# A graph network's source sort, walk tables and first node stage: one pass, wider table loads, other lags

### Which function is being tuned?

```python
edge_index = jnp.stack([src, dst])
x = _layernorm(x + _L0_gnn_ref(x, W_neigh, b_neigh, src, dst), axis=-1)
x = _layernorm(x + _L1_gnn_ref(x, edge_index, W1, W2), axis=-1)
...
# L0: mean of the neighbours
neigh_sum = jax.ops.segment_sum(feat[src], dst, num_segments=N)
h_neigh = neigh_sum / jnp.maximum(deg, 1.0)[:, None]
h = jnp.concatenate([feat, h_neigh], axis=1)
return h @ W_neigh + b_neigh
...
# L1, with loops added to row and col, twice
h = jax.ops.segment_sum(norm[:, None] * x[col], row, num_segments=num_nodes)
xp = (1.0 - ALPHA) * h + ALPHA * x
return (1.0 - beta) * xp + beta * (xp @ W)
```

### Which lines change?

The source sort keeps only its pass by tile, fed straight from the input edges. The walk's table has 8 words of 16 bits for each batch of 6 steps: six with chunk and bank, and two that tell how far gathers and banks must be ahead of the batch; TensorE waits for these two once a batch and no more every three steps. A turn of the walk's loops has three batches with three sets of one-hot matrices, where it had two. In the first node stage the degree's sums move from VectorE to GpSimd, two reciprocals become one of eight values, a copy of one of them moves to ScalarE, only ScalarE and GpSimd's last step wait for the store, and the lags change.

```diff
--- before.py
+++ after.py
@@ -48,10 +48,11 @@
 FAR = 65536.0
 TILE = 2 * P
 TILES = NPAD // TILE
+RING, HOTS = 8, 3
 STEPB = 6
-STEPS = -(-(TILES + J - 1) // (2 * STEPB)) * 2 * STEPB
+WORDS = STEPB + 2
+STEPS = -(-(TILES + J - 1) // (HOTS * STEPB)) * HOTS * STEPB
 BATCHES = STEPS // STEPB
-RING, HOTS = 8, 2
 EQ = EPAD // TILE
 EV, FED = 4, 10
 TILE_TURN = 40
@@ -698,7 +699,7 @@
         return stack.enter_context(nc.sbuf_tensor(f"{name}_{n}", shape, dt))
 
     e.other_i, e.krel = sb("other_i", [P, J], I32), sb("krel", [P, STEPS])
-    e.table, e.close = sb("table", [1, BATCHES, STEPB], I32), sb("close", [1, TILES], U16)
+    e.table, e.close = sb("table", [1, BATCHES, WORDS], U16), sb("close", [1, TILES], U16)
     with Phase(nc, name + "w") as ph:
         pay, key_i = ph.sb("pay", [EQ, TILE, words]), ph.sb("key_i", [EQ, TILE], I32)
         high_i, low_i = ph.sb("high_i", [EQ, TILE], I32), ph.sb("low_i", [EQ, TILE], I32)
@@ -707,7 +708,6 @@
         begun, opened = ph.sb("begun", [EQ, 2, STEPS], BF16), ph.sb("opened", [EQ, 2, TILES], BF16)
         chosen, tile_off = ph.sb("chosen", [EQ, 2, STEPS], BF16), ph.sb("tile_off", [P, STEPS])
         chunk_i, tile_i = ph.sb("chunk_i", [1, BATCHES, STEPB], I32), ph.sb("tile_i", [1, BATCHES, STEPB], I32)
-        tile_s = ph.sb("tile_s", [1, STEPS], I32)
         bank_i, four_i = ph.sb("bank_i", [1, BATCHES, STEPB], I32), ph.sb("four_i", [1, BATCHES, STEPB], I32)
         begun_ps, opened_ps = ph.ps("begun_ps", [P, 512]), ph.ps("opened_ps", [P, 512])
         high_ps, low_ps, other_ps = ph.ps("high_ps", [P, 512]), ph.ps("low_ps", [P, 512]), ph.ps("other_ps", [P, 2, TILE])
@@ -751,13 +751,11 @@
                 flat = [a[:, :, :].rearrange("o b k -> o (b k)") for a in (chunk_i, tile_i)]
                 link(dve.tensor_scalar(flat[0], begun_ps[0:1, 0:STEPS], -1.0, None, ALU.add))
                 link(dve.tensor_scalar(flat[1], tile_off[0:1, :], -1.0, None, ALU.mult))
-                word = [a[:, :, :].rearrange("o b k -> o (b k)") for a in (e.table, bank_i, four_i)]
-                link(dve.tensor_scalar(word[1], flat[1], RING - 1, 24, ALU.bitwise_and, ALU.logical_shift_left))
-                link(dve.tensor_scalar(word[2], flat[0], 2, 8, ALU.logical_shift_right, ALU.logical_shift_left))
-                link(dve.tensor_scalar(tile_s[:, :], flat[1], 16, None, ALU.logical_shift_left))
-                link(dve.tensor_tensor(word[0], flat[0], word[1], ALU.bitwise_or))
-                link(dve.tensor_tensor(tile_s[:, :], tile_s[:, :], word[2], ALU.bitwise_or))
-                link(dve.tensor_tensor(word[0], word[0], tile_s[:, :], ALU.bitwise_or))
+                link(dve.tensor_scalar(bank_i[:, :, :], tile_i[:, :, :], RING - 1, 8, ALU.bitwise_and, ALU.logical_shift_left))
+                link(dve.tensor_scalar(four_i[:, :, :], chunk_i[:, :, :], 2, None, ALU.logical_shift_right))
+                dve.tensor_tensor(e.table[:, :, 0:STEPB], chunk_i[:, :, :], bank_i[:, :, :], ALU.add)
+                dve.tensor_scalar(e.table[:, :, STEPB], four_i[:, :, STEPB - 1], 1.0, None, ALU.add)
+                dve.tensor_scalar(e.table[:, :, STEPB + 1], tile_i[:, :, STEPB - 1], 1.0, None, ALU.add)
                 dve.scalar_tensor_tensor(e.close[:, :], opened_ps[0:1, 0:TILES], float(HOTS * STEPB - 1),
                                          keep.from_one[0:1, 0:TILES], ALU.add, ALU.add)
                 dve.wait_ge(keyed, 1)
@@ -843,16 +841,14 @@
                     for s in range(HOTS):
                         why = "walk_tables counts steps, chunks and tiles"
                         _, word = nc.values_load_multi_w_load_instructions(
-                            flat[0:1, bass.ds(turn * (HOTS * STEPB) + s * STEPB, STEPB)], engines=[mybir.EngineType.PE],
-                            min_val=0, max_val=RING << 24, skip_runtime_bounds_check_because=why)
+                            flat[0:1, bass.ds(turn * (HOTS * WORDS) + s * WORDS, WORDS)], engines=[mybir.EngineType.PE],
+                            min_val=0, max_val=RING << 8, skip_runtime_bounds_check_because=why)
                         pe.wait_ge(hot_ready, turn * HOTS + s + 1)
+                        pe.wait_ge(ready, word[STEPB])
+                        pe.wait_ge(begun, word[STEPB + 1])
                         for k in range(STEPB):
-                            if k % (STEPB // 2) == 0:
-                                until = word[k + STEPB // 2 - 1]
-                                pe.wait_ge(ready, ((until >> 8) & 255) + 1)
-                                pe.wait_ge(begun, ((until >> 16) & 255) + 1)
                             chunk = nc.s_assert_within(word[k] & 255, 0, J - 1, skip_runtime_bounds_check_because=why)
-                            to = nc.s_assert_within(word[k] >> 24, 0, RING - 1, skip_runtime_bounds_check_because=why)
+                            to = nc.s_assert_within(word[k] >> 8, 0, RING - 1, skip_runtime_bounds_check_because=why)
                             for h in range(2):
                                 ins = pe.matmul(bank[:, bass.ds(to * 512 + h * width, summed)], hot[:, s, k, h * P:(h + 1) * P],
                                                 rows[:, bass.ds(chunk, 1), 0:summed], start=False, stop=False, skip_group_check=True)
@@ -1187,13 +1183,14 @@
 
 
 
-    with Phase(nc, "n0", freed="turned added stored y_ready x1_ready sums_ready") as ph:
+    with Phase(nc, "n0", freed="turned added stored y_ready x1_ready sums_ready meaned inverted") as ph:
         wa, wb, b, b_rest = ph.sb("wa", [P, D]), ph.sb("wb", [P, D]), ph.sb("b", [1, D]), ph.sb("b_rest", [1, D])
         bias_part, bias_parts = [ph.sb(f"bias_part{i}", [1, D], BF16) for i in range(3)], ph.sb("bias_parts", [3, GB, D], BF16)
         xs, ag = ph.sb("xs", [P, SLOT, GB, D]), ph.sb("ag", [P, SLOT, GB, ROW])
-        shift, q, part = ph.sb("shift", [P, SLOT, GB]), ph.sb("q", [P, SLOT, GB]), ph.sb("part", [P, SLOT, GB])
-        some = ph.sb("some", [P, SLOT, GB])
-        meaned, mean_steps = slot_sems(ph, "meaned"), ph.sem("mean_steps")
+        shift, q, part = ph.sb("shift", [P, SLOT, GB]), ph.sb("q", [P, SLOT, 2, GB]), ph.sb("part", [P, SLOT, GB])
+        rq, ninths = ph.sb("rq", [P, SLOT, 2, GB]), ph.sb("ninths", [P, GB])
+        counted, mixed, meaned, inverted = (slot_sems(ph, n) for n in ("counted", "mixed", "meaned", "inverted"))
+        mean_steps, pool_step = ph.sem("mean_steps"), ph.sem("pool_step")
         o = ph.sb("o", [P, SLOT, GB, ROW])
         xt, at = ph.sb("xt", [P, SLOT, GB, P]), ph.sb("at", [P, SLOT, GB, P])
         stats, mv, rstd = ph.sb("stats", [P, SLOT, GB, 6]), ph.sb("mv", [P, SLOT, GB, 2]), ph.sb("rstd", [P, SLOT, GB])
@@ -1224,20 +1221,26 @@
                     used = sp.snap(turn + 1)
                     for s in range(SLOT):
 
-                        sp.wait_ge(added[s], used)
                         sp.wait_ge(turned[s], used)
                         sp.dma_start(xs[:, s], block_rows(x, turn, s)).then_inc(x_in[s], 16)
                         sp.dma_start(ag[:, s], block_rows(agg, turn, s)).then_inc(ag_in[s], 16)
 
             @block.gpsimd
             def _(pool):
-                pool.wait_ge(cleared, 1)
+                pool.wait_ge(cleared, 2)
 
                 def degree(turn, s):
 
-                    done(pool, meaned, turn, s)
-                    free(pool, stored, turn, s, 16)
-                    pool.tensor_tensor(o[:, s, :, D + 1], part[:, s, :], q[:, s, :], ALU.mult).then_inc(added[s], 1)
+                    st = Steps(pool, pool_step, turn * SLOT + s, 1)
+                    done(pool, ag_in, turn, s, 16)
+                    free(pool, sums_ready, turn, s)
+                    free(pool, meaned, turn, s)
+                    free(pool, added, turn, s)
+                    pool.tensor_tensor(q[:, s, 0, :], ag[:, s, :, D], keep.ones[:, 0:GB], ALU.add).then_inc(counted[s], 1)
+                    done(pool, counted, turn, s)
+                    st(pool.tensor_tensor(part[:, s, :], q[:, s, 0, :], ninths[:, :], ALU.mult))
+                    st.wait()
+                    pool.tensor_tensor(part[:, s, :], part[:, s, :], keep.ones[:, 0:GB], ALU.add).then_inc(mixed[s], 1)
 
                 def deviation(turn, s):
                     st = Steps(pool, norm_step, turn * SLOT + s, 2)
@@ -1248,7 +1251,13 @@
                     st.wait()
                     pool.tensor_tensor(shift[:, s, :], shift[:, s, :], keep.minus_one[:, :], ALU.mult).then_inc(rstd_ready[s], 1)
 
-                pipeline(pool, (3, deviation), (1, degree))
+                def factor(turn, s):
+
+                    done(pool, mixed, turn, s)
+                    free(pool, stored, turn, s, 16)
+                    pool.tensor_tensor(o[:, s, :, D + 1], part[:, s, :], q[:, s, 0, :], ALU.mult).then_inc(added[s], 1)
+
+                pipeline(pool, (0, degree), (3, deviation), (3, factor))
 
             @block.tensor
             def _(pe):
@@ -1276,16 +1285,18 @@
```

(37 more changed lines are left out.)

### What did one profiled run look like?

One profiled execution on the slowest core, in us unless ns is written; L12 is line 12 of the kernel. 1 busy time (PEld: TensorE's weight loads), 2 busy tenths in 40 slices (PEclk: granted clock), 3 DMA queues, 4 the chain that ended last, 5 costly groups with the idle time before them and its releaser, 6 DMA issues. The chain is left out here.

```text
span 8924.3 us, 108047 instructions
## 1 busy us (share of the span) xinstructions
PE 3789.1 (42%) x19377; PEld 2696.2 (30%) x19378; DVE 4050.4 (45%) x16754; ACT 2341.7 (26%) x6078; POOL 4432.7 (50%) x5747
## 2 busy tenths in 40 slices
PE   4442166761551655366668577771000674000000
PEld 2232155651541554233322255550000563000000
DVE  4443023540220248444465588881023795004488
ACT  0000033550440457322222356551000232000133
POOL 3545600337016013444425466666657445665788
PEclk7665588995885887688888788885555898555555
DMA  1000122442442446311100233331101674110355
GB/s 18 2 1 23 52 70 98 165 152 65 120 126 61 131 153 210 110 33 33 32 12 28 62 102 103 103 104 33 24 23 37 213 252 149 25 25 30 109 201 186
DMA packets 553278, 775.83 MB, mean 87 GB/s; under 512 B 105829, under 2 KB 290595, under 8 KB 552756
## 3 DMA queue, kind: packets, MB, share of 16 engines
q1 hardware_dynamic: 364166, 462.62, 16.4%
q10 hardware_dynamic: 100944, 187.81, 6.0%
q0 software_dynamic: 88000, 123.85, 5.3%
HBM read 474.20 MB, written 308.39 MB: 88 GB/s over the span
## 5 line engine op out<-in xcount | busy, mean ns | idle before, releaser
L335 POOL DMA_INDIRECT by_src<-s_pay_s,s_place_i x392 | 377.2, 962 | 374.7 <-DVE s_pay_s L292 261.9
L1593 POOL DMA_INDIRECT lg_rows<-x,lg_get_s x392 | 372.3, 950 | 139.0 <-issue 118.7
L857 PE MATMUL e1a_bank<-y_rows,e1a_hot 128*128 x1584 | 277.0, 331 | 358.4 <-issue 243.1
L857 PE MATMUL e1b_bank<-y_rows,e1b_hot 128*128 x1584 | 273.3, 328 | 360.5 <-issue 226.3
L857 PE MATMUL e_bank<-x_rows,e_hot 128*128 x1584 | 275.7, 331 | 354.4 <-issue 251.0
L324 PE MATMUL s_run_ps<-s_onehot,ident_h 128*128 128x256 f16 (+1 forms) x1568 | 277.8, 356 | 334.1 <-issue 125.8
L816 POOL DMA_INDIRECT y_rows<-m,s_other_i x196 | 188.4, 961 | 452.8 <-issue 448.6
L1389 POOL TENSOR_TENSOR n_rstd<-n_mv,minus_half 128x4 f32<-128x4 f32 x100 | 101.4, 1014 | 615.3 <-DVE n_mv L1486 615.3
L1617 PE MATMUL lg_z_ps<-gat_wl,lg_tr 128*128 128x512 f32 x392 | 249.7, 723 | 270.9 <-DVE lg_at L1674 155.2
L857 PEld LDWEIGHTS e1a_bank<-y_rows,e1a_hot 128*128 128x128 f32 x1584 | 243.4, 228 | 392.2 <-issue 392.0
L857 PEld LDWEIGHTS e_bank<-x_rows,e_hot 128*128 128x128 f32 x1584 | 242.6, 225 | 387.8 <-issue 387.8
(11 more groups left out here) (481 smaller groups left out, 13843.5 us busy)
## 6 DMA issues: line engine op xcount, KB each, us to landing
n_ag<-agg_dst SPq DMA_DIRECT2D x300, 264.0 KB
n_xs<-x SPq DMA_DIRECT2D x300, 256.0 KB, 3.1
h<-n_ho ACTq DMA_DIRECT2D x200, 264.0 KB, 2.6
n_hs<-h SPq DMA_DIRECT2D x200, 264.0 KB
agg_dst<-e_ev SPq DMA_DIRECT2D x200, 132.0 KB
y<-n_o ACTq DMA_DIRECT2D x100, 264.0 KB
e1a_fed<-y SPq DMA_DIRECT2D x200, 132.0 KB
m<-e1a_ev SPq DMA_DIRECT2D x200, 132.0 KB
```

What stands on the lines that cost most here:

```text
L335: pool.indirect_dma_start(out=target, out_offset=bass.IndirectOffsetOnAxis(ap=place_i[:, s, k:k + 1], axis=0), in_=pay_s[:, s, k, :], in_o ...
L857: ins = pe.matmul(bank[:, bass.ds(to * 512 + h * width, summed)], hot[:, s, k, h * P:(h + 1) * P], rows[:, bass.ds(chunk, 1), 0:summed], s ...
L1593: pool.indirect_dma_start(out=rows[:, s, k, i, :], out_offset=None, in_=x, in_offset=bass.IndirectOffsetOnAxis(ap=get_s[:, s, i, k:k + 1], ...
```

### How fast was the old version?

| | |
|---|---|
| median of 3 runs | 8930.65 us (8922.08 to 8932.45) |
| the profiled execution's own time, its span | 8926.03 us, 8924.3 us |
| first and second sort pass by source | 39 to 430 us, 430 to 801 us |
| walk tables | 801 to 842 us |
| walk e0, GpSimd's gathers in it | 842 to 1476 us, 843 to about 1100 us |
| first node stage | 1476 to 1992 us, 516 us: PE busy 363.4, DVE 261.8, ACT 258.8, POOL 155.9 us |
| walks e1a and e1b | 1992 to 2641 us, 2641 to 3280 us |
| table loads of two successive batches in e0, during the gathers | begin at 972.9 and 1031.1 us, 58.2 us apart |
| turns of two batches in e0, from 1201.8 to 1296.1 us | 8 turns, 11.8 us each |
| TensorE's idle time ahead of a batch in e0 after the gathers | 1.28 to 2.21 us |

### Did it help?

Run time went down by 5.0%.

| | before | after |
|---|---|---|
| median | 8926.86 us (8914.26 to 8932.45, 8 runs) | 8479.33 us (8474.35 to 8489.44, 8 runs) |
| span of the profiled execution | 8924.3 us | 8479.8 us |
| ratio, 95% interval | | 0.9502 [0.9491, 0.9512] |

The change takes 447.5 us off. The forecast was 8395 us with a range from 8325 to 8455: the direction was right, but 84 us of the forecast gain did not come. Two executions, one of the kernel before (9032.48 us) and one of the last experiment (19408.53 us), ran at a granted clock of 0.606 and 0.182 where the others had about 0.71, and no ratio here counts them, nor does the 8413.28 us of the last experiment.

What follows compares the result with a forecast made beforehand. Savings count in full since the three places run one after another on one core; TensorE's instruction stream paces the walks. Sort 390, walks 110 and node stage 35 sum to 535, so 8395 us, range 8325 to 8455.

Steps and rivals of the forecast that it cites:

- The main cause: Source sort: one of two passes goes, the surviving one keeps its 196 scatters; 390 us less.
- the step that failed: Three walks: TensorE's instruction stream sets the pace, so dropping 12 unpacking operations a batch saves 110 us.
- one batch more in the same time: Walks while GpSimd gathers: a batch takes about 46 us for 58, so one more fits, 7 us a walk.
- The first node stage: Store wait of 1.99 us a block goes, a new VectorE-GpSimd loop takes 4.5 us for 4.8: 35 us over 100 blocks.
- The strongest way to lose the gain: Walks' bank wait meets ScalarE's clearing, 2.2 us 198 times, 436 us; node loop 1.4 us longer: about 8930 us, no chance given.
- the named ends of the node stage: Ends of the forecast range for the first node stage: a gain of 0 or 80 us.

Runs made afterwards that it cites:

- the last experiment: Changed kernel with VectorE's mean one block later (lag 1 for 0) in the first node stage: 8413.28 us, ratio 0.9467 to the kernel before.
- e0: Not a run: the walk between the walk tables and the first node stage, 635.1 us in the kernel before and 626.2 us in the changed kernel.

### Why was the prediction right in direction and wrong in size?

**The main cause.** One sort pass by source in place of two is 389 of the 447 us. With that pass alone taken out of the kernel before, the time fell by 397 us (8498.8 us for 8895.35, ratio 0.9556), and the walks by source over the edges, now sorted only by tile, took 638.8 and 640.1 us for 641.6 and 641.1. The prediction put this term at 390 us, the distance between the starts of the two passes, and it came out at 388.8. It could be read that well because the pass that stays does the same work as before, 196 scatters of 0.96 us each: the second pass took 374.6 us, and the one that is left takes 376.7.

**The walks: the step that failed.** A walk multiplies 66 batches of six steps, each after a load of its table words into TensorE's registers; the first six fall into the time in which GpSimd gathers the rows. The forecast was 30 us a walk after the gathers, 7 us during them, 110 us for three; measured were 8.9, 13.1 and 13.9 us, 36 in all: 74 us short, most of what the forecast missed by. It argued that TensorE's instruction stream sets the pace after the gathers, and that 12 unpacking operations fewer give about 0.5 us a batch. The first half is right, the price was wrong twice.

The register operations were priced by their duration of 36 ns, 12 of them at 0.43 us, or by the gap of 0.41 us that they leave in mid-batch. But the sequencer starts one only every 0.1 us, and it does so ahead of the batch too. In the kernel before, the six operations ahead of a batch:

```profile
L852 PEldq ALU_OP  x3: 36/36/36, 1233.1 to 1233.3; - x3
```

```profile
L853 PEldq ALU_OP  x3: 36/36/36, 1233.4 to 1233.6; - x3
```

Six in 0.6 us, twice a batch: the 12 were worth 1.2 us and not 0.5.

The second error outweighs it. The sum had no term for the table load, as if it stayed the same, and the load went from 1.26 to 2.22 us on the mean in walk e0. Its time lies wholly in the stream: 1.2 us less and 0.96 us more leave about 0.2 us, and 0.14 were measured (5.90 to 5.76 us a batch). The cause is the width of the words and not their number: with the same eight words in 32 bits, and two masks added, the load took 0.73 us, the batch 4.32 us, and the time was 8187 us, 265 us under the 8452 us that the changed kernel would take on that chip. With six packed 32-bit words and one unpacking a batch the load took 1.32 us and a batch 5.32.

Four loads measured after the gathers of walk e0 stand side by side: eight words of 16 bits, with 16 bytes from one batch to the next, 2.22 us; six of 32 bits, 24 bytes apart, 1.3 us; six of 32 bits, 32 bytes apart, 0.86 us; eight of 32 bits, 32 bytes apart, 0.72 us. The second and the third show the place of the words at work as well: the kernel before with its words moved from 24 to 32 bytes apart gained 64 us. The place does not explain the 16-bit loads, though the step between batches grew with the width in that run: in the changed kernel the loads of even and of odd batches, 16 bytes apart, took 2.27 and 2.19 us on the median, and none after the gathers of walk e0 took less than 1.97. Why the chip reads them so is not shown.

The Trainium skill, page "Runtime: NRT & Kernel Launch", section "Instruction fetch mechanics", gives about 200 ns a register for TENSOR_LOAD, the instruction of these loads, where it speaks of those that the runtime puts ahead of a kernel. By that a load of eight words would take about 1.6 us (an estimate by that page); for these loads from a table in SBUF the measured 2.22 and 0.72 us lie on either side of it, and the measurement decides.

During the gathers the forecast was one batch more in the same time, with batches of 46 us for 58: 1.0 us for each of the 12 operations, which the 0.70 us that it quotes does not give. Their starts lie 1.40 us apart on the mean. The batches after the first did get that much faster at once, 38 and 41 us for 56 and 56 in e0, but the later ones got slower, 61, 66 and 57 for 58, 54 and 35: there the multiplications came one by one, some 2 us apart. Batch 6, counted from 0, began 276 to 277 us after the walk's start for 278 to 279, 1.4 to 2.1 us earlier in the three walks and not 7. With turns of two batches, with six words and with eight 32-bit words it began after 276 us too. So what is taken from TensorE's stream in these 276 us buys nearly nothing. What fixes that moment stays open: it comes 28 to 31 us after the start of GpSimd's last gather, and the slowing of TensorE's instructions ends with it. The length of the turn is not the cause, since turns of two batches slowed in the same way.

The Trainium skill, page "Runtime: NRT & Kernel Launch", section "Instruction fetch mechanics", says that a sequencer fetches its instructions through a DMA queue of its own. Whether these fetches are what waits behind the gathers no run here shows; the profile before has 168 packets in its two queues of the kind "instruction" in the whole execution, about as many as the 162 late register operations of one walk's gathers, so it is not one fetch for each.

**The first node stage.** The forecast saw the loop that the change removes (VectorE waiting 1.99 us a block for the store) and the one that it makes, VectorE and GpSimd in lockstep: degree, mean, sums, deviation, factor, next degree. It sized that at 4.5 us a block for 4.8 and took 35 us for 100 blocks, though 0.3 us a block make 30; it is 4.71 us for 4.83, and 16.6 us in all. The part from the reciprocal to the end of the factor was well read: 4.35 us before, 4.25 us now (1301.04 to 1305.29 us). The rest of the loop is the next degree, 0.20 us, and two hand-overs that have no term in the sum: 0.17 us of idle time on GpSimd between factor and degree, and 0.09 us from the degree's end to the reciprocal. Together that is 4.71 us. That the lockstep is what set it is shown by the mean moved one block later: VectorE's 198 us of waiting for the degree went, and the stage fell from 497.6 to 471.0 us. It stopped there at 4.42 us a block; that a loop through TensorE and ScalarE holds it there is read from the waits and not shown by a run.

**The other side.** The strongest way to lose the gain was that waiting for the banks of a whole batch at its start costs 2.2 us each time, 436 us, with 140 us more in the node stage; added to the 8395 us that makes 8971 us and not the 8930 that the prediction names. It did not happen: the three walks got 36 us shorter, and with eight 32-bit words, where the load took 0.73 us, the gap ahead of a batch fell to 1.1 to 1.4 us, with the same waits once a batch.

**The range.** It went from 8325 to 8455 us, which is the sum with the walks at 180 and at 50 us alone; with the named ends of the node stage as well, 80 and 0 us, it would have been 8280 to 8490, and the measured 8479 us would have lain in it by luck, since the walks gained 36 us and so less than their least. What it lacked was a rival in which an instruction that the change rewrites, the table load, gets longer.

### What carries over to other kernels?

Where an engine's sequencer sets the pace, price register operations by the distance of their starts (0.1 us here) and not by their duration (0.036 us), and price every load of registers anew when the type, number or place of its words changes: 16-bit words cost 1.5 us more than the same eight words in 32 bits, which at some 60 batches after the gathers in each of three walks is 265 us of the kernel. A stage whose first part has its end set by something else (here the first 276 us of a walk) gives nearly nothing back for faster work inside that part. When a wait of a loop is taken away, write down the next loop with its hand-overs; in the node stage the two loops removed gained 0.1 and 0.3 us a block, since the next was close.

### What did the runs show of the hardware that was not expected?

- After the gathers of walk e0, TensorE's load of eight 16-bit words from SBUF into registers took 2.0 to 2.4 us, of eight 32-bit words 0.59 to 0.86 us. ScalarE's loads of four 16-bit words in the walks took 0.88 us at the least.
- There, six 32-bit words took 0.8 to 1.1 us at multiples of 48 bytes and 1.5 to 1.7 us 24 bytes further; at multiples of 32 bytes they took 0.82 us on the median.
- While GpSimd issued a gather every 1.27 us, TensorE's sequencer in the kernel before started a register operation only every 1.40 us, where it was every 0.1 us later; this outlasted the start of the last gather by some 28 us.
